# The first weights split on ScalarE and VectorE, and the expert gate's logits as wide products

### What is the reference?

```python
# layer 1: cross attention to given tokens
scores = where(mask[:, None, :], einsum('bsd,bmd->bsm', hidden, memory) / sqrt(D), -1e30)
out = where(any(mask, -1)[:, None, None], softmax(scores) @ memory, 0)
# layer 2: self attention, then experts (E=16, top K=6) and a shared expert
x = x + softmax(causal(q @ k.T / sqrt(HD))) @ v @ wo          # q, k, v of rmsnorm(x)
t = rmsnorm(x, ln2_w)
probs = softmax(t @ gate_w.T)
topv, topi = top_k(probs, K); topv = topv / sum(topv)
cw = zeros((T, E)).at[arange(T)[:, None], topi].add(topv)
hh = silu(einsum('td,eid->eti', t, eg_w)) * einsum('td,eid->eti', t, eu_w)
out = x + einsum('eti,edi,te->td', hh, ed_w, cw) + shared(t)
# layer 3: latent cross attention; layer 4: feed-forward with block-wise fp8 rounding
```

### What was edited?

In `phase_a` the two high parts of the first weights are written by ScalarE and the two low parts by VectorE, at given places of their orders; GpSimd no longer touches them. VectorE's check of which batches have any token comes after the second group's statistics. In `phase_moe` the gate's logits are computed transposed, four groups of 32 x 512, with both parts of the gate as the stationary operand; ScalarE copies them out, and a product with a folded identity turns them back and adds the two parts. The norm and logits of groups 2 and 3 come before the first pass, and the second half's statistics before the first half's gate. What is left out of the diff, at "...", declares semaphores.

```diff
@@ -240,11 +240,12 @@
                 pool.wait_ge(mask_in, 16)
                 pool.tensor_scalar(mbias, mask8[:], 1.0e30, -1.0e30, ALU.mult, ALU.add).then_inc(consts, 1)
-                for n in range(2):
-                    pool.wait_ge(w_in[n], 16)
-                    pool.tensor_scalar(w.hi[:, n], w.raw[:, n], 1.0, None, ALU.mult).then_inc(w_hi, 1)
-                    pool.wait_ge(w_hi, n + 1)
-                    pool.tensor_tensor(w.lo[:, n], w.raw[:, n], w.hi[:, n].bitcast(F32), ALU.subtract)
+            def flat(a):
+                return a.rearrange("p a k c -> p (a k c)")
+
+            def act_weights(act, n):
+                act.wait_ge(w_in[n], 16)
+                act.activation(flat(w.hi[:, n]), flat(w.raw[:, n]), ACT.Copy).then_inc(w_hi, 1)
             def act_xn(act, g):
                 act.wait_ge(gn.inverse, g + 1)
@@ -294,10 +295,12 @@
                 act_exp(act, 0)
                 act_pT(act, 0)
                 act_lnT(act, 2)
+                act_weights(act, 0)
                 act_xn(act, 3)
                 act_exp(act, 1)
                 act_lnT(act, 3)
                 act_pT(act, 1)
+                act_weights(act, 1)
                 act.wait_ge(x_turned, 3)
                 gn.act_tiles(act, e, 0, xn[:, 0], 1)
                 act_exp(act, 2)
@@ -399,10 +402,14 @@
                     done.then_inc(x_added, 1)
                     ve.wait_ge(x_added, g + 1)
+                def weights(n):
+                    ve.wait_ge(w_hi, n + 1)
+                    ve.tensor_tensor(flat(w.lo[:, n]), flat(w.raw[:, n]), flat(w.hi[:, n]).bitcast(F32), ALU.subtract)
+
                 first(0)
+                first(1)
                 ve.wait_ge(mask_in, 16)
                 gn.link(ve, ve.tensor_reduce(valid[:], mask8[:].rearrange("p (b m) -> p b m", b=BATCHES), X_AXIS, ALU.max))
-                first(1)
                 first(2)
                 maxima(0)
                 first(3)
@@ -412,8 +419,10 @@
                 maxima(1)
                 gn.invert_rms(ve, group_tiles(0))
                 maxima(2)
+                weights(0)
                 finish(1)
                 group_statistics(ve, gn, e.X, group_tiles(1))
+                weights(1)
                 maxima(3)
                 gn.ve_low(ve, w, 0, xT_ps)
                 finish(2)
@@ -847,7 +856,14 @@
     return done
-def norm_statistics(ve, n, half, src, eps, centred):
+def late_statistics(ve, n, src):
+
+    for t in range(EARLY, BATCHES):
+        last = ve.bn_stats(n.st[:, t], src[:, t])
+    n.link(ve, last)
+
+
+def norm_statistics(ve, n, half, src, eps, centred, measured=False):
     def link(instruction):
         n.link(ve, instruction)
@@ -855,10 +871,8 @@
-    if half == 1:
-        for t in range(EARLY, BATCHES):
-            last = ve.bn_stats(n.st[:, t], src[:, t])
-        link(last)
+    if half == 1 and not measured:
+        late_statistics(ve, n, src)
@@ -990,8 +1004,10 @@
         bank = [ctx.enter_context(nc.psum_tensor(f"m_bank{i}", [P, GW], F32)) for i in range(8)]
         g_ps, u_ps, o_ps = bank[0:2], bank[2:4], bank[6:8]
         cwT_ps = (bank[4], bank[5], bank[4], bank[5])
-        logits_ps = (bank[6], bank[4])
-        nrm.banks = [(bank[0], bank[1]), (bank[2], bank[3]), (bank[4], bank[5]), (bank[4], bank[5])]
+
+        lgT_ps, logits_ps = (bank[6], bank[7], bank[6], bank[7]), bank[4]
+        lgT, fold = sb("lgT", [2 * EXPERTS, 2, GW]), sb("fold", [2 * EXPERTS, EXPERTS])
+        nrm.banks = [(bank[0], bank[1]), (bank[2], bank[3]), (bank[6], bank[7]), (bank[4], bank[5])]
         PAD = EXPERTS // 2
         HALF_TILES = BATCHES // 2
...
@@ -1022,17 +1039,17 @@
         def gate_clear(ve):
             ve.memset(cw[:, :, EXPERTS:CW_ROWS], 1.0)
+            ve.tensor_tensor(fold[:], e.ident[0:2 * EXPERTS, 0:EXPERTS], e.ident[0:2 * EXPERTS, EXPERTS:2 * EXPERTS],
+                             ALU.add).then_inc(folded, 1)
             ve.memset(pre[0][:], 0.0)
             link(ve, ve.memset(pre[1][:], 0.0))
         def gate_shift(ve, half):
-            lps = logits_ps[half][:, 0:HALF_TILES * 2 * EXPERTS].rearrange("p (t a e) -> p t a e", a=2, e=EXPERTS)
+            lps = logits_ps[:, 0:HALF_TILES * EXPERTS].rearrange("p (t e) -> p t e", e=EXPERTS)
             ve.wait_ge(logits_done, half + 1)
-            link(ve, ve.tensor_copy(lg[:], lps[:, :, 0]))
-            link(ve, ve.tensor_tensor(lg[:], lps[:, :, 1], lg[:], ALU.add))
-            link(ve, ve.tensor_reduce(gmx[:], lg[:], X_AXIS, ALU.max))
-            ve.tensor_tensor(lg[:], lg[:], spread(gmx[:]), ALU.subtract).then_inc(g_shift, 1)
+            link(ve, ve.tensor_reduce(gmx[:], lps, X_AXIS, ALU.max))
+            ve.tensor_tensor(lg[:], lps, spread(gmx[:]), ALU.subtract).then_inc(g_shift, 1)
         def gate_choose(ve, half):
@@ -1062,20 +1079,35 @@
             ve.tensor_tensor(cw[:, half * HALF_TILES:(half + 1) * HALF_TILES, 0:EXPERTS], sel[:], spread(inv[:]),
                              ALU.mult).then_inc(cw_ready, 1)
-        def pe_logits(pe, half):
+        def pe_logits(pe, g):
+
+            if g == 0:
+                pe.wait_ge(mw.gate_split, 2)
+            pe.wait_ge(nrm.lo_done, KT * (g + 1))
+            for k in range(KT):
+                for h in (hT_hi, hT_lo):
+                    mm = pe.matmul(lgT_ps[g][0:2 * EXPERTS, :], mw.gate_parts[:, k].rearrange("p a e -> p (a e)"),
+                                   h[:, k, g * GW:(g + 1) * GW], start=(k == 0 and h is hT_hi),
+                                   stop=(k == KT - 1 and h is hT_lo), skip_group_check=True)
+            mm.then_inc(lgT_done, 1)
+
+        def pe_turn_logits(pe, half):
             if half == 0:
-                pe.wait_ge(mw.gate_split, 2)
-            pe.wait_ge(nrm.lo_done, KT * 2 * (half + 1))
+                pe.wait_ge(folded, 1)
             for b in range(HALF_TILES):
-                t = half * HALF_TILES + b
-                out = logits_ps[half][:, b * 2 * EXPERTS:(b + 1) * 2 * EXPERTS]
-                for k in range(KT):
-                    for h in (hT_hi, hT_lo):
-                        mm = pe.matmul(out, h[:, k, t * P:(t + 1) * P], mw.gate_parts[:, k].rearrange("p a e -> p (a e)"),
-                                       start=(b == 0 and k == 0 and h is hT_hi), stop=(k == KT - 1 and h is hT_lo),
-                                       skip_group_check=True)
+                if b % GROUP == 0:
+                    pe.wait_ge(lgT_out, 2 * half + b // GROUP + 1)
+                c = (b % GROUP) * P
+                mm = pe.matmul(logits_ps[:, b * EXPERTS:(b + 1) * EXPERTS], lgT[:, b // GROUP, c:c + P], fold[:],
+                               start=(b == 0), stop=True, skip_group_check=True)
             mm.then_inc(logits_done, 1)
+
+        def act_logits(act, g):
+            act.wait_ge(lgT_done, g + 1)
+            if g >= 2:
+                act.wait_ge(logits_done, 1)
+            act.activation(lgT[:, g % 2], lgT_ps[g][0:2 * EXPERTS, :], ACT.Copy).then_inc(lgT_out, 1)
         def pe_turn_weights(pe, half):
@@ -1138,11 +1170,7 @@
                     pe_gate_up(pe, it, i)
                 if (before := lagging(it, i, first)) is not None:
                     pe_down(pe, *before)
-                if first and i in (1, 2):
-                    norm_tensor(pe, nrm, e.ident[:], i + 1)
-                if first and i == 3:
-                    pe_logits(pe, 1)
-                if first and i == 7:
+                if first and i == 5:
                     pe_turn_weights(pe, 1)
         def act_silu(act, it, i):
@@ -1157,16 +1185,15 @@
         def act_pass(act, it, first=False):
             for i in range(STEPS):
-                act_silu(act, it, i)
+                if not (first and i < 2):
+                    act_silu(act, it, i)
                 if i > 0:
                     act_hi(act, it, i - 1)
                 elif not first:
                     act_hi(act, it - 1, STEPS - 1)
-                if first and i in (1, 2):
-                    act_high(act, i + 1)
-                if first and i == 4:
+                if first and i == 2:
                     act_exp(act, 1)
-                if first and i == 8:
+                if first and i == 6:
                     act_weights(act, 1)
         def ve_add(ve, it, i):
@@ -1192,13 +1219,11 @@
                 if not (isinstance(it, int) and S < 2):
                     ve.wait_ge(in_lod, S - 1)
                 ve.tensor_tensor(inner[:, par], u_ps[par][:], gated[:, par], ALU.mult).then_inc(inner_done, 1)
-                if first and i in (1, 2):
-                    ve_low(ve, i + 1)
+                if first and i == 1:
+                    gate_shift(ve, 1)
+                if first and i == 2:
+                    gate_choose(ve, 1)
                 if first and i == 3:
-                    gate_shift(ve, 1)
-                if first and i == 4:
-                    gate_choose(ve, 1)
-                if first and i == 5:
                     gate_weigh(ve, 1)
```

(33 more changed lines are left out.)

### What did one profiled run look like?

How to read it: one execution, slowest core, us unless ns; L and a number is a source line. 1 busy time by engine, 2 the same in 40 slices (tenths; PEclk the granted TensorE clock), 3 DMA queues, 4 the chain that set the end, 5 groups by cost and what they waited for, 6 DMA issues and landing times. The chain is left out here.

```text
span 1596.6 us, 25831 instructions
## 1 busy us (share of the span) xinstructions
PE 1481.4 (93%) x9484; PEld 1316.7 (82%) x9484; DVE 864.9 (54%) x1643; ACT 666.2 (42%) x1912; POOL 640.5 (40%) x498
## 2 busy tenths in 40 slices
PE   3799999999999978999999999968999999869997
PEld 3689999989999867888888888855899999858886
DVE  7744433433346754543334344455666667578885
ACT  3565545444544443322222222234555555444442
POOL 5043421421335521473645545241544444225553
PEclk8899999999999987999999999979999999989998
DMA  6201010010000013223231321141000000000000
GB/s 217 103 1 59 21 54 1 1 54 1 1 1 1 2 36 75 61 81 96 70 104 61 114 60 63 42 136 54 1 1 1 1 0 1 1 1 10 14 14 17
DMA packets 30982, 65.19 MB, mean 41 GB/s; under 512 B 4964, under 2 KB 11428, under 8 KB 29352
## 3 DMA queue, kind: packets, MB, share of 16 engines
q1 hardware_dynamic: 29224, 61.16, 12.2%
q10 hardware_dynamic: 1664, 2.76, 0.6%
HBM read 61.66 MB, written 2.24 MB: 40 GB/s over the span
## 5 line engine op out<-in xcount | busy, mean ns | idle before, releaser
L1214 POOL TENSOR_TENSOR in_lo<-inner,in_hi 128x512 fp32r<-128x512 f32 x100 | 129.4, 1294 | 247.7 <-ACT in_hi L1156 247.7
L1189 DVE TENSOR_TENSOR gated<-m_bank,spread_cw 128x512 f32<-128x512 f32 x100 | 69.1, 691 | 217.6 <-ACT m_bank L1151 217.6
L1151 ACT ACTIVATE m_bank<-m_bank 128x512 f32<-128x512 f32 x100 | 58.1, 582 | 300.6 <-PE m_bank L931 300.4
L712 POOL TENSOR_TENSOR b_prob<-b_prob,b_rec 128x512 f32<-128x512 f32 x64 | 66.7, 1042 | 253.9 <-DVE b_rec L675 253.9
L929 PE MATMUL m_bank<-m_hT_hi,m_hi 128*128 128x512 f32 x400 | 161.4, 404 | 2.3 <-DVE gated L1189 2.3
L930 PE MATMUL m_bank<-m_hT_lo,m_hi 128*128 128x512 f32 x400 | 160.5, 401 | 0.0
L931 PE MATMUL m_bank<-m_hT_hi,m_lo 128*128 128x512 f32 x400 | 160.3, 401 | 0.0
L610 ACT ACTIVATE b_prob<-b_prob,b_nmax 128x128 f32<-128x128 f32 x256 | 99.2, 389 | 79.2 <-DVE b_nmax L669 79.2
L1761 ACT ACTIVATE t_prob<-t_bank,t_nmax 128x128 f32<-128x128 f32 x256 | 90.5, 369 | 90.6 <-DVE t_nmax L1835 90.6
L929 PE MATMUL m_bank<-m_hi,in_hi 128*128 128x256 f32 x400 | 112.4, 281 | 0.0
L929 PE MATMUL b_ring<-hT_hi,w_hi 128*128 128x512 f32 x256 | 107.2, 419 | 4.9 <-DVE ao_lo L642 2.6
(11 more groups left out here) (320 smaller groups left out, 4414.6 us busy)
## 6 DMA issues: line engine op xcount, KB each, us to landing
spread_cw<-cw_rows SPq DMA_DIRECT2D x104, 128.0 KB, 2.9
w_raw<-in_w_attn SPq DMA_DIRECT2D x8, 1024.0 KB, 5.5
m_raw<-in_w_moe SPq DMA_DIRECT2D x20, 384.0 KB, 3.8
spread_cw<-cw_rows SPq DMA_DIRECT2D x16, 224.0 KB, 2.9
fw_raw<-in_w_ffn SPq DMA_DIRECT2D x1, 3072.0 KB, 10.4
spread_cw<-cw_rows SPq DMA_DIRECT2D x16, 192.0 KB, 2.8
spread_cw<-cw_rows SPq DMA_DIRECT2D x16, 160.0 KB, 2.7
X<-in_x SPq DMA_DIRECT2D x4, 512.0 KB, 12.4
```

The source lines that it names most:

```text
L712: pool.tensor_tensor(prob[:, h], prob[:, h], over_groups(rec[:, j % 2, h]), ALU.mult).then_inc(norm_done, 1)
L1151: act.activation(g_ps[i % 2][:], g_ps[i % 2][:], ACT.Silu).then_inc(silu_done, 1)
L1189: ve.tensor_tensor(gated[:, par], g_ps[par][:], spread_cw[:, j], ALU.mult).then_inc(gated_done, 1)
L1214: pool.tensor_tensor(in_lo[:, i % RING], inner[:, i % 2], in_hi[:, i % RING].bitcast(F32), ALU.subtract).then_inc(in_lod, 1)
```

### How fast was the old version?

| | before |
|---|---|
| median of 3 runs (lowest to highest) | 1598.66 us (1595.14 to 1599.09) |
| profiled execution: its own time | 1598.51 us |
| its span in the profile | 1596.6 us |
| busy PE / DVE / ACT / POOL | 93% / 54% / 42% / 40% |
| granted TensorE clock, mean | 0.966 |
| first matmul of self attention | 67.0 us |
| expert stage: first turn, first gate product, first scaled gate output (DVE) | 593.3, 602.8, 619.9 us |
| expert stage: last gate product starts | 1041.1 us |
| 128x512 on DVE (product from PSUM) / on ACT | 0.69 / 0.58 us |

### What was predicted before the run?

VectorE's order, blocked by GpSimd, was taken to bound the first stage (8.5 us gain); in the expert stage 5.5 us leave TensorE's nearly gapless first pass. Together 14 us off 1598.66, about 1585 us, range 1578 to 1592.

### Faster or slower?

The edit saved 1.3% of the run time.

The changed kernel takes 1578.02 us (median of 4 runs, 1575.97 to 1580.20) against 1598.88 us: the ratio is 0.9868, interval 0.9845 to 0.9890, some 21 us less.

The account below looks back on a forecast made before the run.

Parts of the forecast that it names:

- VectorE's order of work bounds the first stage, and GpSimd's passes lock it out for 15.2 us: Up to 67 us: VectorE sets the pace; four small operations stretched beside GpSimd's weight passes, 15.2 us of blocking should go.
- The net of the first stage: Up to 67 us: 15.2 us of blocking less 5.5 and 1.2 of added work, about 8.5 us earlier.
- 5.5 for VectorE's subtractions: First stage: two added 128x2048 subtractions on VectorE cost at most 2.8 us each, 5.5 in all.
- 1.2 for ScalarE's copies: First stage: two copies, 2.3 us each; the first falls into idle time, the second delays the first feature group's tiles.
- The work moved out of the first pass: Expert stage: two turns and the second half's logits move into TensorE's idle gap, 611.5 to about 620.6 us; some 5.5 us saved.
- 3.6 for the second half's logits: Expert stage, first pass: 32 narrow logits matmuls issue about 0.11 us apart at full speed, 3.6 us leaving the pass.
- 2 for the turns of two groups: Expert stage, first pass: two turns move into TensorE's idle gap, about 2 us leaving the pass.
- The gate's weights about 2 us later: Expert stage: the gate's weights come about 2 us later behind the reordered turns, counted as cancelled by the earlier silu.
- ScalarE's first silu no longer behind the second half's statistics: Expert stage: the first silu stops waiting for those statistics, counted as cancelling the gate weights' delay of about 2 us.
- each ends as a pass ends: First stage: VectorE's four stretched 4-column operations, 3.61, 2.60, 5.30 and 4.36 us, each end as a GpSimd weight pass ends.

### Why was the prediction right in its first half and too small in its second?

The change makes the kernel about 21 us faster, 1578.0 against 1598.9 us; 14 us were forecast, and the result lies just below the range of 1578 to 1592 us. Two causes make the gain. In the first stage VectorE is no longer locked out by GpSimd, which used to split the first weights beside it: that part alone took the kernel to 1590.9 us, 0.9957 of before (0.9938 to 0.9976), about 7 us. In the expert stage logits in wide products and an order that puts the second half's norm and logits ahead of the first pass took it alone to 1586.3 us, 0.9932 (0.9910 to 0.9954), about 11 us. The 3 us that the two leave of the 21 lie within these intervals.

1. **VectorE's order of work bounds the first stage, and GpSimd's passes lock it out for 15.2 us: right.** With the four passes put back into the changed kernel, for a result that nothing uses, four of VectorE's small operations lasted 4.82, 4.34, 3.48 and 2.62 us again, self attention began at 72.7 instead of 58.9 us, and the kernel took 12 us more. The Trainium skill says on its page "SBUF — State Buffer", section "Who interferes with whom", that a VectorE instruction with two SBUF inputs contends with a GpSimd instruction that reads SBUF, and that `tensor_scalar` can contend through its 2-port modes. The trace agrees: of the four locked operations two were `tensor_scalar` and two had both inputs in SBUF, while a group's batch statistics, started at 26.00 us beside a pass, kept their 1.4 us.

2. **The net of the first stage, 15.2 less 5.5 for VectorE's subtractions and 1.2 for ScalarE's copies, about 8.5 us: nearly right.** The subtractions took 2.28 us each, 4.6 in all, the copies 1.91 each. The first matmul of self attention came 8.1 us sooner in the profile of the changed kernel and 6.0 to 7.0 in four other executions with the same first stage; the timed gain of this part is 7 us. What the moved check of the mask adds was not measured by itself.

3. **The work moved out of the first pass, 5.5 us (3.6 for the second half's logits, 2 for the turns of two groups): right in sum, partly by luck.** With the logits left as narrow products but all of them placed ahead of the first pass, the stretch from VectorE's first scaled gate output to the last gate product took 416.6 us, against 421.6 with the second half's inside the first steps: 5.0 us. The terms were others: before the change the third group's turns already ran ahead of the pass, in the gap in which TensorE waited for the gate (from 616.3 us), so only the fourth group's 0.8 us (626.6 to 627.4) left the pass, and the logits took 4.1 us (631.7 to 635.8), because they slowed while they ran.

4. **The gate's weights about 2 us later, ScalarE's first silu no longer behind the second half's statistics, the two cancelling: the step that failed.** It priced the new order and left out what the wide products do to the stretch ahead of the first pass. From the expert stage's first matmul, which turns its input, to the first scaled gate output took 26.5 us before; I took that as unchanged, and it took 22.9. VectorE got the logits 1.9 us sooner after that first turn, and the gate's weights were copied out 2.1 us sooner, not 2 us later. The silu was no longer what the first output waited for, which is the other 1.5 us: that half of the step held. The forecast would have been near the truth for a change of the order alone. With narrow logits the order moved the copying of the gate's weights from 18.2 to 21.1 us behind the first turn, much as forecast, and the whole stretch grew from 27.3 to 28.4 us; the wide products then brought that copying to 15.7 us.

The four combinations show it, each in us from the first turn of the expert stage to the first scaled gate output, and from there to the start of the last gate product, all with the new first stage, beside the timed ratio to the kernel before:

| logits | second half's norm and logits inside the first steps | second half's ahead of the first pass |
|---|---|---|
| narrow | 27.3 + 421.6 = 448.9; 0.9957 | 28.4 + 416.6 = 445.0; 0.9939 |
| wide | 23.9 + 419.6 = 443.5; 0.9920 | 22.9 + 414.7 = 437.6; 0.9868 |

Down a column is the width, 5.4 and 7.4 us; along a row is the order, 3.9 and 5.9 us. I forecast the order, 5.5 us, and gave the width nothing. These are single profiled executions; two others with wide logits ahead of the first pass took 436.2 and 440.6 us, so differences of 2 to 3 us are not told apart here. In the timed ratios the order with narrow logits, 0.9957 against 0.9939, is not clear of noise either; the other three differences are, the width with the second half inside the first steps only just.

Part of what the width brings is TensorE's clock. The narrow products, 32 columns each, began at the higher level, and their spacing went from 0.11 to 0.21 us while they ran, in each of the four profiled executions that have them; the first gate products behind them were then at 1.2 GHz too. The wide logits kept their spacing of 0.23 us in all four executions that have them. With all logits ahead of the first pass, the two traces tell what the 5.5 us between 28.4 and 22.9 us are. The slower spacing is 2.1 of them (32 products took 5.7 us, which at 0.11 us are 3.6). VectorE's two more operations, which copy the narrow logits and add their two parts, are 0.65. Then the gate's weights were ready and waited 1.9 us for TensorE, which was still busy with the slowed gate products and the turns behind them; with wide logits they did not wait. So about 4 of the 5.5 us are the clock's, read from one execution of each kernel.

An experiment that changes the clock alone is missing. Products that feed nothing, put ahead of the narrow logits to keep TensorE busy, raised the granted clock between the first gate product and the first scaled output from 0.79 to 0.85 (1.00 with wide logits, 0.70 before), and the stage took 441.4 instead of 445.0 us, half of the way to the 437.6 of the wide ones. The timed runs, 1585.2 against 1586.8 us with overlapping intervals, do not confirm that gain. A wait ahead of the narrow products is not needed for the fall: with these fillers it was 0.17 instead of 2.95 us, and the spacing still rose, 2.7 instead of 1.2 us after the first of them; and in the kernel before, the second half's narrow products slowed at 634.5 us although TensorE had not waited since 620.6 us. Nor do wide logits always keep the clock: in two of four executions with them the first gate products ran at 1.2 GHz for about 3 us, once with all of them ahead of the first pass (granted clock 0.90) and once with the second half's inside the first steps (0.72, waiting included).

The shorter self attention in the profile of the changed kernel, 523.7 against 526.4 us from its first matmul to the expert stage's first turn, is not shown to be an effect of the change: it took 523.4 and 523.3 us with either part alone, and 527.4 us in an execution with the changed first stage and the new order, whose self attention is the same program.

### What carries over to other kernels?

When an operation on a few columns lasts microseconds, look at what the neighbouring engine is doing at that time. Here the neighbour was GpSimd, and giving the large work to VectorE itself, 2.28 us a block, was cheaper than being held for up to 5.3 us. When a change replaces a product's shape and also moves it, price both: the stretch that waits for the product, and TensorE's clock in it, are part of the shape's price here. Read a stretch's clock in several executions before a cause is given for it.

### What did the runs show of the hardware beyond that?

The locked operations were not all held to the end of GpSimd's pass. Against its pass with one input (5.36 us), the `tensor_scalar` operations ended with the pass (at 25.79 and 35.78 us, the passes at 25.77 and 35.75), but the `scalar_tensor_tensor` ones ended 1.7 us ahead of it (24.11 and 34.08 us, the passes at 25.83 and 35.80), once in each of two kernels. The prediction said that each ends as a pass ends. Against the pass with two inputs (4.5 us) both kinds were held to its end. The page "SBUF — State Buffer" of the Trainium skill, section "Who interferes with whom", has an operation with two SBUF inputs contend with GpSimd's reads alone, through the shared read interface; that fits an earlier release, if that pass ends its reads 1.7 us before its writes, which no run here shows.
